# Normalised rows and lone-token rows made by GpSimd instead of VectorE in the long and segment stages

## The chip, the cores and the metric

One Trainium2 chip, one core. The time is device microseconds of one execution of the whole kernel, as the median of several executions.

## What is computed

A small decoder of two layers over x of shape (8, 128, 128): a gated recurrence, a rotary cross attention and a routed feed-forward of 16 experts plus shared ones; then layer 1: a self attention over all tokens ("long"), a self attention among the tokens of the same segment ("segment"), a fusion of both, an attention to given keys with a mask, and a second routed feed-forward. The part around the change, cut to its core:

```python
n = layernorm(x)                                   # (x - mean) / sqrt(var + eps)
long = mha(n, lt_w_in, lt_b_in, lt_w_out, lt_b_out, 16)
seg = argmax(n @ protos.T)                          # one of 8 segments per token
short = mha(n, st_w_in, st_b_in, st_w_out, st_b_out, 16, mask=same_segment(seg))
short = where(tokens_in(seg) > 1, short, n)         # a token alone in its segment keeps its row
x = x + concat(long, short) @ fus_w.T + fus_b
```

## The kernel before

Each engine has an instruction stream of its own, written out by hand and tied to the others by semaphores. The attentions run as a software pipeline over pairs of sequences. A pair goes through three stages: as `r` its projections and the first stacks are made, as `p` its scores and their maxima, as `q` its weighting and division. One call of `stage(r, p, q, nxt, late, ...)` on every engine is one step, so that three pairs are in work at once. `attention_de` (L327) takes the order long 0, segment 0, long 1, segment 1, ... segment 3, then four given pairs. A segment pair uses the same two sequences, and so the same normalised rows `xn`, as the long pair before it.

The normalised rows of the next long pair are prepared in the segment stage before it. VectorE computes mean and variance (`norm_stats`, L1334), GpSimd the reciprocal root (`rsqrt`, L434), and VectorE makes `xn` (`norm_apply`, L1351, two instructions of line L1355) near the end of its stage. Ahead of that it calls `alone` (L1513) for the segment pair: two instructions on 128x2 elements (L1517, L1518) give flags "alone" and "not alone", and two (L1521) give `lone_x`, the rows of tokens that are alone. `alone` reads the `xn` that `norm_apply` then overwrites, hence the wait on `d_lx` between them. `short_rows` (L1561) reads flags and rows three stages after the segment pair entered, for the pair that is then called `late`.

What follows the two in VectorE's stream is the next stage's `maxima` (L1438): reductions L1442 of the scores in PSUM, first those of half 0, then half 1. TensorE's next stage is: transposed scores of the pair in `q`, half 1 (`scores_T`); the stack of the pair in `p` (`stack_T`, waits for GpSimd's `split_low`); the two transposes of `xn` (`normed`, L976, L819); `scores` of `p`, half 1; `scores_T` of `q`, half 0, which waits for the maxima of half 0 since it overwrites their bank; then `inputs`, the projections, which need ScalarE's copy of the transposes (`evac_xT`, L603). GpSimd's stage is: `copy_values` of `p`; `split_high` and `split_low` of `r` for sequence 0; `copy_values`; `rsqrt`; then `split_high` and `split_low` for sequence 1 (L512 to L532). Its next stage begins with `copy_values` (L493) again.

Only three segment stages have a long pair behind them. The fourth has a given pair behind it, whose rows VectorE goes on making at another place.

Of the kernel before, what the change touches and what calls it, by code (L numbers as in the profile page):

```python
# [44 lines left out]
ALU = mybir.AluOpType  # L45
# [12 lines left out]
LN_STEPS = 2  # L58
# [17 lines left out]
def one(ap):  # L76

    return ap.rearrange("p a n -> p (a n)")


def program(nc, A, out):
    ctx = ExitStack()
    with ctx:
# [6 lines left out]
        def sem(name):  # L90
# [4 lines left out]
        xn = sb("xn", [128, B, D])  # L95
# [3 lines left out]
        mv = sb("mv", [128, B, 2])  # L99
        ln_var = sb("ln_var", [128, HALF])  # L100
        minus_half = sb("minus_half", [128, HALF])
        rstd = sb("rstd", [128, B])
# [54 lines left out]
        lone = sb("lone", [128, 2, 2, 2])  # L157
        lone_x = sb("lone_x", [128, 2, 2, D])
        seg_m = sb("seg_m", [128, 2, 4])
# [65 lines left out]
        wait_held, wait_held_p = sem("wait_held"), sem("wait_held_p")  # L225
# [5 lines left out]
        ln_stats, ln_step, xn_done, xnT_ps, xnT_sb, x_done, x_end = (  # L231
            sem(n) for n in ("ln_stats", "ln_step", "xn_done", "xnT_ps", "xnT_sb", "x_done", "x_end"))
# [30 lines left out]
        LN_B, LN_C, LN_D, LN_F = 2, 6, 8, 16  # L263
# [79 lines left out]
        def seq(b):  # L343

            return one(x_all[:, bass.ds(b, 1), :]) if not isinstance(b, int) else x_all[:, b, :]
# [87 lines left out]
        def _(pool):  # L433
# [91 lines left out]
            def split_low(r, s):  # L525
                q_all, k_all, _ = stacks_of(r)
                qq, kk, _ = parts(r, s)
                qs = q_all[:, s, :].rearrange("p (h c) -> p h c", c=SLOT)
                ks = k_all[:, s, :].rearrange("p (h c) -> p h c", c=SLOT)
                pool.wait_ge(u_hi, r.n + s + 1)  # L530
                pool.tensor_tensor(qs[:, :, 16:24], heads(qq), qs[:, :, 0:8], ALU.subtract)
                pool.tensor_tensor(ks[:, :, 8:16], heads(kk), ks[:, :, 0:8], ALU.subtract).then_inc(u_lo, 1)  # L532

            def stage(r, p, q, nxt=None, late=None, ahead=None, last=None):
                if p:
                    copy_values(p, 0)
                if r:
                    if r.kind == "segment":
                        segment_rows(r)
                    split_high(r, 0)  # L540
                    split_low(r, 0)
                if p:
                    copy_values(p, 1)
                if ahead:
                    rsqrt(ahead, 4, at=4)
                if nxt and nxt.kind != "given":
                    rsqrt((LN_B if nxt.kind == "cross" else LN_D) + nxt.norm, 2)
                if r:
                    split_high(r, 1)
                    split_low(r, 1)  # L550
                if nxt and nxt.kind == "given":
                    at = slot_of(nxt)
                    rsqrt(LN_D + nxt.norm, 2, at=at)
                    pool.wait_ge(e_any, 3 * nxt.i + 3)
                    pool.tensor_tensor(rstd_any[:, at:at + 2], rstd[:, at:at + 2], mask_any[:, :, 1], ALU.mult)\
                        .then_inc(e_q, 1)
                if r and r.kind == "cross" and r.i:
                    weights_low(r.i - 1, r.i - 1)
                if r and r.kind == "given" and r.i >= 2:
                    weights1_low(r.i - 2, r.i - 2)  # L560
# [772 lines left out]
        def _(dve):  # L1333
# [17 lines left out]
            def norm_apply(first, count, group, at=0, scale=rstd):  # L1351

                dve.wait_ge(ln_step, LN_STEPS * group + LN_STEPS)
                for k in range(count):
                    dve.tensor_scalar(xn[:, at + k, :], seq(first + k), mv[:, at + k, 0:1],  # L1355
                                      scale[:, at + k:at + k + 1], ALU.subtract, ALU.mult).then_inc(xn_done, 1)
# [26 lines left out]
            for b in range(B):  # L1383
                op = dve.tensor_copy(mix_rep[:, b, :].rearrange("p (n c) -> p n c", n=NS),
                                     mix_e[:, b, :].unsqueeze(2).to_broadcast([128, NS, D // NS]))
# [124 lines left out]
                dve.wait_ge(d_lx, 9 * i + 6)  # L1510
                dve.tensor_reduce(seg_m[:, :, 2], seg_cnt[:, :, :], X, ALU.add).then_inc(d_lx, 1)

            def alone(p):  # L1513

                i = p.i
                dve.wait_ge(d_lx, 9 * i + 7)
                dve.tensor_scalar(lone[:, i % 2, :, 0], seg_m[:, :, 2], 1.0, None, ALU.is_equal)  # L1517
                dve.tensor_scalar(lone[:, i % 2, :, 1], seg_m[:, :, 2], 1.0, None, ALU.not_equal).then_inc(d_lx, 1)  # L1518
                dve.wait_ge(d_lx, 9 * i + 8)
                for s in range(2):  # L1520
                    op = dve.tensor_scalar(lone_x[:, i % 2, s, :], xn[:, s, :], lone[:, i % 2, s, 0:1], None, ALU.mult)  # L1521
                op.then_inc(d_lx, 1)

            def masks_given(p):

                i = p.i
# [33 lines left out]

            def short_rows(q):  # L1561
                dve.wait_ge(d_long, q.i + 1)
                for s in range(2):
                    op = dve.scalar_tensor_tensor(short[:, s, :], bk4[:, 256 + 128 * s:384 + 128 * s],
                                                  lone[:, q.i % 2, s, 1:2], lone_x[:, q.i % 2, s, :], ALU.mult,
                                                  ALU.add)
                op.then_inc(d_short, 1)
# [118 lines left out]
            def stage(r, p, q, nxt=None, late=None, ahead=None, last=None):  # L1686
                if p:
                    maxima(p, 0, 0)
                if r and r.kind == "given":
                    dve.wait_ge(e_q, r.i + 1)  # L1690
                    norm_apply(2 * r.i, 2, LN_D + r.norm, at=slot_of(r), scale=rstd_any)
                if p:
                    maxima(p, 0, 1)
                if r and r.kind == "cross":
                    rotate(r, 0)
                if r and r.kind == "cross" and not p:
                    add_read(1)
                    dve.wait_ge(x_done, 2)
                if r and r.kind == "segment":
                    counts(r)  # L1700
                if q:
                    normalise(q, 0)
                if late:
                    short_rows(late)
                if nxt and nxt.kind != "given":
                    norm_stats(2 * nxt.i, 2, (LN_B if nxt.kind == "cross" else LN_D) + nxt.norm)
                if ahead:
                    if ahead == LN_C:
                        dve.wait_ge(x_done, 4)
                    else:  # L1710
                        dve.wait_ge(x_end, 2)
                    norm_stats(0, 4, ahead, at=4)
                if last:
                    low_part(last, 0)
                    clamp(last, 0)
                if last == LN_F:
                    route1_scores(0)

                if p:
                    maxima(p, 1, 0)  # L1720
                if last == LN_C:
                    route_scores(0)
                if p:
                    maxima(p, 1, 1)
                if r and r.kind == "given":
                    inputs_given(r, q)
                if r and r.kind == "cross":
                    rotate(r, 1)
                if r and r.kind == "long":
                    inputs_segment(segment(r.i))  # L1730
                if q:
                    normalise(q, 1)
                if last == LN_C:
                    route_pairs(0)
                if last == LN_F:
                    route1_weights(0)
                if ahead:
                    norm_apply(0, 4, ahead, at=4)
                if late:
                    outputs(late)  # L1740
                if nxt and nxt.kind == "given":
                    masks_given(nxt)
                    dve.wait_ge(x_done, OUT_D + nxt.i + 1)
                    norm_stats(2 * nxt.i, 2, LN_D + nxt.norm, at=slot_of(nxt))
                if r and r.kind == "segment":
                    alone(r)
                if nxt and nxt.kind != "given":
                    if r and r.kind == "segment":
                        dve.wait_ge(d_lx, 9 * r.i + 9)
                    norm_apply(2 * nxt.i, 2, (LN_B if nxt.kind == "cross" else LN_D) + nxt.norm)  # L1750
                if q and q.kind in ("cross", "given"):
                    outputs(q)
                if last:
                    if last == LN_C:
                        dve.wait_ge(x_done, 5)
                    else:
                        dve.wait_ge(x_end, 3)
                    early_stats(4, 2)
# [195 lines left out]
```

## Time and profile before

| | us |
|---|---|
| median of 3 runs | 479.72 |
| lowest, highest | 477.74, 481.43 |
| the profiled execution | 484.09 |
| its span, first to last instruction | 482.3 |
| TensorE busy | 428.6 (89%) |
| VectorE busy | 363.8 (75%) |
| ScalarE busy | 279.9 (58%) |
| GpSimd busy | 165.3 (34%) |

Busy times are those of the span of the profiled execution. The span leaves out some 1.8 us before the first and after the last instruction. The long and segment stages lie between 197.7 and about 300 us of it. Busy shares do not say which engine sets the time: for that the chain of waits and the timeline at the place of the change are read.

### The profile page before, as it was taken

How to read it: one execution, taken by the hardware profiler on the slowest of the kernel's cores; microseconds unless marked ns; L12 is line 12 of the kernel's file. 1: busy time of each engine (PE TensorE's matmuls, PEld its weight loads, DVE VectorE, ACT ScalarE, POOL GpSimd, SP SyncE). 2: the span in 40 equal slices, each digit the busy share in tenths (PEclk: the TensorE clock that was granted, in tenths of full speed). 3: DMA queues.
4: the chain of work that ended last, by engine and by line, in shares of the span. 5: the costliest groups of instructions: out<-in, count | busy, mean ns of one | idle time of the engine just before them, and what ended most of it. 6: DMA issues, size and time to landing. Idle time of an engine off the chain costs nothing.

```text
span 482.3 us, 12495 instructions
## 1 busy us (share of the span) xinstructions
PE 428.6 (89%) x4765; PEld 268.3 (56%) x4765; DVE 363.8 (75%) x910; ACT 279.9 (58%) x431; POOL 165.3 (34%) x297
## 2 busy tenths in 40 slices
PE   8997988869769999879899998889879699999996
PEld 3554555535336666446566665544444357767775
DVE  3856566858898888665788988657777575999995
ACT  2515436552647777267476766536554577777763
POOL 6124223302358887443433434124441011211110
PEclk9999579997999999988799998879999999999999
DMA  8000000010011123000000000010100001221101
GB/s 274 2 1 11 24 14 22 25 51 21 18 33 50 49 71 109 2 1 23 14 24 23 25 23 23 23 34 24 37 18 18 23 7 38 58 77 44 44 2 45
DMA packets 18293, 17.20 MB, mean 36 GB/s; under 512 B 2490, under 2 KB 16706, under 8 KB 18242
## 3 DMA queue, kind: packets, MB, share of 16 engines
q1 hardware_dynamic: 18100, 16.45, 11.1%
q8 instruction: 34, 0.56, 0.5%
q14 instruction: 15, 0.12, 0.1%
q10 hardware_dynamic: 144, 0.07, 0.0%
HBM read 11.79 MB, written 0.52 MB: 26 GB/s over the span
## 4 chain that ended last, share of the span: by engine, by line
PE 63%; DVE 20%; ACT 8%; issue 4%; POOL 2%; DMA 2%; SPq 0%; DVEq 0%; POOLq 0%; ACTq 0%
PE bk L952 6%; PE sc L899 6%; DVE smax L1442 4%; ACT probs L647 3%; PE bk L1293 3%; PE bk L1283 3%; PE bk L1285 3%; PE sc L1133 3%; PE sc L1135 3%; PE sc L1134 3%; PE bk L932 3%; PE bk L1017 2%; PE bk L998 2%; PE bk L824 2%; DVE gated L1788 2%
## 5 line engine op out<-in xcount | busy, mean ns | idle before, releaser
L1442 DVE TENSOR_REDUCE smax<-sc 128x8 f32<-128x1024 f32 x64 | 77.8, 1218 | 45.4 <-PE sc L899 45.3
L647 ACT ACTIVATE probs<-sc 128x1024 f32<-128x1024 f32 x64 | 65.5, 1028 | 28.3 <-PE sc L899 27.6
L1776 DVE SCALAR_TENSOR_TENSOR x_all<-bk,comb,x_all 128x128 f32<-128x128 f32 x192 | 53.7, 342 | 1.4 <-PE bk L1293 1.3
L568 POOL TENSOR_TENSOR gated_lo<-gated,gated_hi 128x512 f16<-128x512 f32 x36 | 41.8, 1161 | 28.1 <-ACT gated_hi L743 26.4
L778 ACT ACTIVATE probs<-sc,w 128x512 f32<-128x512 f32 x64 | 40.8, 686 | 16.5 <-PE sc L1135 16.5
L952 PE MATMUL bk<-probs,v_pad 128*32 128x128 f32 x1024 | 45.7, 303 | 3.2 <-ACT qkv L653 2.7
L1854 DVE TENSOR_TENSOR p_lo<-probs,p_hi 128x1024 f16<-128x1024 f32 x32 | 38.4, 1223 | 2.9 <-ACT p_hi L785 2.4
L666 ACT ACTIVATE qmT<-bk 128x512 f16<-128x512 f16 x32 | 19.1, 597 | 33.9 <-PE bk L936 33.9
L476 POOL TENSOR_TENSOR w_lo<-w,w_hi 128x1024 f16<-128x1024 f32 x8 | 18.0, 2250 | 60.4 <-ACT w_hi L643 60.4
L662 ACT ACTIVATE qkT<-bk 128x1024 f16<-128x1024 f16 x32 | 32.7, 1022 | 8.1 <-PE bk L878 8.1
L743 ACT ACTIVATE gated_hi<-gated 128x512 f16<-128x512 f32 x36 | 22.7, 630 | 24.7 <-DVE gated L1788 24.6
L1457 DVE RECIPROCAL inv_sum<-num_sum 128x128 f32<-128x128 f32 x32 | 30.3, 946 | 8.7 <-DMA num_sum<-weighted_sb 8.6
L952 PEld LDWEIGHTS bk<-probs,v_pad 128*32 128x32 f32 x1024 | 26.8, 117 | 15.1 <-issue 10.7
L899 PE MATMUL sc<-qkT 24*128 24x128 f16 (+1 forms) x512 | 27.0, 227 | 8.0 <-ACT probs L647 7.9
L1242 PE MATMUL bk<-w_hi,gated_hi 128*128 128x128 f16 x144 | 26.0, 219 | 8.7 <-issue 3.8
L899 PE MATMUL sc<-qmT,qkT 32*128 32x128 f16 x512 | 26.8, 227 | 4.2 <-DVE smax L1442 3.4
L1283 PE MATMUL bk<-w_hi,p_hi 128*128 128x128 f16 x256 | 30.3, 219 | 0.0
L1285 PE MATMUL bk<-w_lo,p_hi 128*128 128x128 f16 x256 | 30.3, 219 | 0.0
L512 POOL CAST q_stack<-qkv 128x256 f16<-128x256 f32 x16 | 6.4, 401 | 68.1 <-PE bk L936 29.3
L899 PEld LDWEIGHTS sc<-qkT 24*128 24x128 f16 (+1 forms) x512 | 15.8, 96 | 22.6 <-issue 19.4
L439 POOL TENSOR_SCALAR ln_var<-mv 128x2 f32<-128x2 f32 (+1 forms) x18 | 4.5, 250 | 67.0 <-DVE mv L1343 66.8
L1133 PE MATMUL sc<-xT_hi,w_hi 128*128 128x512 f16 x64 | 24.8, 387 | 2.0 <-DVE xT_lo L1573 2.0
(256 smaller groups left out, 1098.2 us busy)
## 6 DMA issues: line engine op xcount, KB each, us to landing
w<-in_w SPq DMA_DIRECT2D x8, 514.0 KB, 3.4
num_sum<-weighted_sb SPq DMA_DIRECT2D x64, 64.0 KB, 2.1
w<-in_w SPq DMA_DIRECT2D x18, 192.0 KB, 2.4
wd<-in_wd SPq DMA_DIRECT2D x1, 644.0 KB
x_all<-in_x SPq DMA_DIRECT2D x2, 256.0 KB, 3.6
ctxT<-in_ctx_t SPq DMA_DIRECT2D x4, 128.0 KB, 3.2
ctx_tok<-in_ctx SPq DMA_DIRECT2D x4, 128.0 KB, 2.5
mask_in<-in_mask SPq DMA_DIRECT2D x4, 128.0 KB, 3.0
```

Source lines behind the costliest of these rows:

```text
L568: pool.tensor_tensor(gated_lo[:, k % DEPTH, :], gated[:, k % DEPTH, :], gated_hi[:, k % DEPTH, :], ALU.subtract).then_inc(c_glo, 1)
L647: act.activation(probs[:, n % 2, half, :], sc[half][:, :], ACT.Exp, scale=HD ** -0.5).then_inc(u_exp, 1)
L662: act.activation(qkT[:, n % 3, :, :].rearrange("p a b -> p (a b)"), bk7h, ACT.Copy).then_inc(u_qkT, 1)
L778: act.activation(hid[:, k % 2, fc, :], (bank_a, bank_b, bank_c, bank_d)[fc], ACT.Gelu, bias=w1[:, k // 2, 1024 + fc:1025 + fc]).then_inc(f ...
L899: mm = pe.matmul(sc[half][:, jj * 512 + g * 128:jj * 512 + (g + 1) * 128], stationary(r, g), moving(r, g), start=not mask, stop=True, skip ...
L952: mm = pe.matmul(WEIGHTED[32 * g:32 * g + 32, 128 * half:128 * half + 128], v_pad[:, s, 2 * g + half, 32 * jj:32 * jj + 32], probs[:, s, h ...
L1133: pe.matmul(bank, w1_hi[:, slot, c], xT_hi[:, t], start=True, stop=False)
L1283: pe.matmul(dst, hid_hi[:, h, fc, t], w1_hi[:, slot, c], start=b == 0 and fc == 0, stop=False, skip_group_check=True)
L1285: pe.matmul(dst, hid_hi[:, h, fc, t], w1_lo[:, slot, c], start=False, stop=False, skip_group_check=True)
L1442: dve.tensor_reduce(smax[:, s, 8 * half:8 * half + 8], sc[half][:, :].rearrange("p (h k) -> p h k", k=S), X, ALU.max).then_inc(u_max, 1)
L1776: op = dve.scalar_tensor_tensor(x_all[:, bb, :], (bk4, bk5)[k % 2][:, b * 128:(b + 1) * 128], w, x_all[:, bb, :], ALU.mult, ALU.add)
L1854: dve.tensor_tensor(hid_lo[:, k % 2, fc, :], hid[:, k % 2, fc, :], hid_hi[:, k % 2, fc, :], ALU.subtract).then_inc(f_lo, 1)
```

## The change

`alone` and, for long pairs, `norm_apply` leave VectorE's stage and are written behind GpSimd's last `split_low` of the stage. GpSimd waits for the count of the segment (`d_lx`), and for its own `rsqrt`. The second flag is made with "greater than 1" instead of "not equal 1"; counts are at least 1. VectorE's `norm_apply` remains for cross pairs. `short_rows` gets a wait for GpSimd's rows.

```diff
--- before.py
+++ after.py
@@ -531,6 +531,24 @@
                 pool.tensor_tensor(qs[:, :, 16:24], heads(qq), qs[:, :, 0:8], ALU.subtract)
                 pool.tensor_tensor(ks[:, :, 8:16], heads(kk), ks[:, :, 0:8], ALU.subtract).then_inc(u_lo, 1)
 
+            def alone(p):
+
+                i = p.i
+                pool.wait_ge(d_lx, 9 * i + 7)
+                pool.sem_inc(wait_held_p, 1)
+                pool.tensor_scalar(lone[:, i % 2, :, 0], seg_m[:, :, 2], 1.0, None, ALU.is_equal)
+                pool.tensor_scalar(lone[:, i % 2, :, 1], seg_m[:, :, 2], 1.0, None, ALU.is_gt).then_inc(d_lx, 1)
+                pool.wait_ge(d_lx, 9 * i + 8)
+                for s in range(2):
+                    op = pool.tensor_scalar(lone_x[:, i % 2, s, :], xn[:, s, :], lone[:, i % 2, s, 0:1], None, ALU.mult)
+                op.then_inc(d_lx, 1)
+
+            def norm_apply(p):
+                pool.wait_ge(ln_step, LN_STEPS * (LN_D + p.norm) + LN_STEPS)
+                for s in range(2):
+                    pool.tensor_scalar(xn[:, s, :], seq(2 * p.i + s), mv[:, s, 0:1], rstd[:, s:s + 1], ALU.subtract,
+                                       ALU.mult).then_inc(xn_done, 1)
+
             def stage(r, p, q, nxt=None, late=None, ahead=None, last=None):
                 if p:
                     copy_values(p, 0)
@@ -548,6 +566,12 @@
                 if r:
                     split_high(r, 1)
                     split_low(r, 1)
+                if r and r.kind == "segment":
+                    alone(r)
+                    if nxt and nxt.kind == "long":
+                        pool.wait_ge(d_lx, 9 * r.i + 9)
+                if nxt and nxt.kind == "long":
+                    norm_apply(nxt)
                 if nxt and nxt.kind == "given":
                     at = slot_of(nxt)
                     rsqrt(LN_D + nxt.norm, 2, at=at)
@@ -1510,17 +1534,6 @@
                 dve.wait_ge(d_lx, 9 * i + 6)
                 dve.tensor_reduce(seg_m[:, :, 2], seg_cnt[:, :, :], X, ALU.add).then_inc(d_lx, 1)
 
-            def alone(p):
-
-                i = p.i
-                dve.wait_ge(d_lx, 9 * i + 7)
-                dve.tensor_scalar(lone[:, i % 2, :, 0], seg_m[:, :, 2], 1.0, None, ALU.is_equal)
-                dve.tensor_scalar(lone[:, i % 2, :, 1], seg_m[:, :, 2], 1.0, None, ALU.not_equal).then_inc(d_lx, 1)
-                dve.wait_ge(d_lx, 9 * i + 8)
-                for s in range(2):
-                    op = dve.tensor_scalar(lone_x[:, i % 2, s, :], xn[:, s, :], lone[:, i % 2, s, 0:1], None, ALU.mult)
-                op.then_inc(d_lx, 1)
-
             def masks_given(p):
 
                 i = p.i
@@ -1560,6 +1573,7 @@
 
             def short_rows(q):
                 dve.wait_ge(d_long, q.i + 1)
+                dve.wait_ge(d_lx, 9 * q.i + 9)
                 for s in range(2):
                     op = dve.scalar_tensor_tensor(short[:, s, :], bk4[:, 256 + 128 * s:384 + 128 * s],
                                                   lone[:, q.i % 2, s, 1:2], lone_x[:, q.i % 2, s, :], ALU.mult,
@@ -1742,12 +1756,8 @@
                     masks_given(nxt)
                     dve.wait_ge(x_done, OUT_D + nxt.i + 1)
                     norm_stats(2 * nxt.i, 2, LN_D + nxt.norm, at=slot_of(nxt))
-                if r and r.kind == "segment":
-                    alone(r)
-                if nxt and nxt.kind != "given":
-                    if r and r.kind == "segment":
-                        dve.wait_ge(d_lx, 9 * r.i + 9)
-                    norm_apply(2 * nxt.i, 2, (LN_B if nxt.kind == "cross" else LN_D) + nxt.norm)
+                if nxt and nxt.kind == "cross":
+                    norm_apply(2 * nxt.i, 2, LN_B + nxt.norm)
                 if q and q.kind in ("cross", "given"):
                     outputs(q)
                 if last:
```

## Rows read from the trace of the kernel before

**Rows 1.** The page, part 4: the chain that ended last, shares by engine.
```profile
PE 63%; DVE 20%; ACT 8%; issue 4%; POOL 2%; DMA 2%; SPq 0%; DVEq 0%; POOLq 0%; ACTq 0%
```
**Rows 2.** Busy time by window: the long and segment stages; columns engine busy us, clock, DMA.
```profile
197.70:300.00 102.30, 92.09 (x1288) 58.84 (x1286) 78.11 (x177) 66.44 (x97) 38.29 (x107) 0.93 0.06 19
```
**Rows 3.** Who waited for whom in 197 to 300 us: total us, times, longest.
```profile
PE sc L899 <- ACT probs L647: 6.3, 11, 1.5
...
PE sc L899 <- DVE smax L1442: 2.3, 4, 1.2
```
**Rows 4.** Groups by shape, VectorE: busy us, mean ns, then idle before and releaser.
```profile
L1355 DVE TENSOR_SCALAR xn<-x_all,mv,rstd 128x128 f32<-128x128 f32 x40 | 11.9, 354 | 2.5 <-POOL rstd L441 2.4
...
L1521 DVE TENSOR_SCALAR lone_x<-xn,lone 128x128 f32<-128x128 f32 x8 | 1.9, 285 | 0.1
...
L1517 DVE TENSOR_SCALAR lone<-seg_m 128x2 f32<-128x2 f32 x4 | 1.1, 267 | 0.0
...
L1518 DVE TENSOR_SCALAR lone<-seg_m 128x2 f32<-128x2 f32 x4 | 0.6, 157 | 0.0
```
**Rows 5.** Timeline, second segment stage into third long: start, duration, engine, line, [idle before].
```profile
245.55 0.47 POOL L532 TENSOR_TENSOR k_seg<-qkv,k_seg 128x128 f16<-128x128 f32 x1
...
246.15 0.48 DVE L1521 TENSOR_SCALAR lone_x<-xn,lone 128x128 f32<-128x128 f32 x2
...
246.67 0.60 DVE L1355 TENSOR_SCALAR xn<-x_all,mv,rstd 128x128 f32<-128x128 f32 x2
...
247.16 0.49 PE L819 MATMUL bk<-ident,xn 128*128 128x128 f32 x2
...
247.19 2.45 DVE L1442 TENSOR_REDUCE smax<-sc 128x8 f32<-128x1024 f32 x2
...
247.97 0.40 PE L899 MATMUL sc<-qkT 30*128 30x128 f16 x8 [0.32 <-ACT probs L647]
248.08 0.39 ACT L603 ACTIVATE xnT<-bk 128x256 f32<-128x256 f32 x1
...
248.55 0.23 PE L899 MATMUL sc<-qmT,qkT 32*128 32x128 f16 x2 [0.18 <-DVE smax L1442]
```
**Rows 6.** Timeline, TensorE, the same wait one segment later (third into fourth long).
```profile
273.17 0.40 PE L899 MATMUL sc<-qmT,qkT 32*128 32x128 f16 x8 [0.18 <-DVE smax L1442]
```
**Rows 7.** Groups by shape, GpSimd: what its nearest kinds of instruction take.
```profile
L441 POOL TENSOR_TENSOR rstd<-ln_var,minus_half 128x2 f32<-128x2 f32 x12 | 8.7, 723 | 1.0
L493 POOL COPY v_pad<-qkv 128x128 f32<-128x128 f32 x24 | 7.3, 302 | 11.8 <-issue 11.5
...
L531 POOL TENSOR_TENSOR q_seg<-qkv,q_seg 128x128 f16<-128x128 f32 x8 | 3.5, 433 | 0.7
...
L439 POOL TENSOR_SCALAR ln_var<-mv 128x2 f32<-128x2 f32 x12 | 2.8, 231 | 29.6 <-DVE mv L1343 29.6
```
**Rows 8.** Timeline, GpSimd, its next split after the second segment stage.
```profile
250.74 0.40 POOL L512 CAST q_stack<-qkv 128x256 f16<-128x256 f32 x1 [4.40 <-ACT qkv L658]
```
**Rows 9.** Timeline, first segment stage into second long, three engines.
```profile
218.20 0.43 POOL L532 TENSOR_TENSOR k_seg<-qkv,k_seg 128x128 f16<-128x128 f32 x1
...
219.26 1.23 DVE L1442 TENSOR_REDUCE smax<-sc 128x8 f32<-128x1024 f32 x1 [1.79 <-PE sc L899]
...
220.84 0.39 PE L819 MATMUL bk<-ident,xn 128*128 128x128 f32 x2
```
**Rows 10.** Timeline, fourth segment stage into the first given pair.
```profile
294.71 0.48 POOL L532 TENSOR_TENSOR k_seg<-qkv,k_seg 128x128 f16<-128x128 f32 x1
...
296.98 0.50 DVE L1521 TENSOR_SCALAR lone_x<-xn,lone 128x128 f32<-128x128 f32 x2
...
297.19 0.40 PE L899 MATMUL sc<-qkT 30*128 30x128 f16 x8 [0.66 <-ACT probs L647]
...
298.75 0.61 PE L899 MATMUL sc<-qmT,qkT 32*128 32x128 f16 x8 [1.16 <-DVE smax L1442]
```
**Rows 11.** Busy time by window: a stretch at low granted clock, and the hand-over of rows 5.
```profile
234.00:241.00 7.00, 7.00 (x77) 4.20 (x73) 4.55 (x12) 2.81 (x5) 2.07 (x7) 0.55 0.00 0
...
246.40:249.00 2.60, 2.10 (x36) 1.45 (x35) 2.56 (x6) 2.19 (x4) 0.00 (x0) 1.00 0.17 50
```

## The prediction

> **What bounds the kernel now.** I read the chain that ended last first: TensorE holds 63% of it, VectorE 20%, GpSimd 2% [rows 1]. Then the windows over the long and segment stages: in 102.3 us TensorE is busy for 92.1, VectorE for 78.1, GpSimd for 38.3 [rows 2]. So VectorE has little room and GpSimd much, but only the waits tell what relief of VectorE is worth. There TensorE's scores wait for VectorE's maxima 2.3 us in all, four times, and for ScalarE's exponentials 6.3 us [rows 3]. The four waits for maxima add up to the most that a faster VectorE can remove directly; of them 0.18 us lies at the hand-over from the second segment stage to the third long pair [rows 5], 0.18 us at the next [rows 6], 1.16 us at the last segment stage [rows 10]. The fourth is elsewhere, in a stage without moved work. At the first segment stage none shows: VectorE itself then sits idle for 1.79 us, waiting for TensorE [rows 9].
>
> **What leaves VectorE.** Three times two `xn` (354 ns each), four times two `lone_x` (285 ns) and four pairs of flags (267 and 157 ns) [rows 4]: 3 x 0.71 + 4 x 0.57 + 4 x 0.42 = 6.1 us by single durations. Overlapped as they run, lone_x takes 0.48 and xn 0.60 us a time [rows 5], so about 5.3 us. If all of it lay on the path the kernel would be 1.1% faster. It does not, so each hand-over is worked out.
>
> **What GpSimd takes.** The trace has no GpSimd tensor_scalar on 128x128. Its small one, 128x2, takes 231 ns [rows 7]; that is the price of each flag. For the large ones, the copy of 128x128 f32 is the lower bound, 302 ns; a two-input subtraction takes 433 ns; and the two-element power, 723 ns, is the dearest instruction of the stage and my upper bound [rows 7]. A tensor_scalar reads one tensor like the copy but does arithmetic, for `xn` two steps. I take 0.36 us, between copy and subtraction and nearer to the copy.
>
> The Trainium skill (GPSIMD Engine Reference, sections 3 and 4.1) speaks against such a move for two-input work, which it puts at about twice VectorE's time, and calls one-input work roughly line-rate. Here the subtraction's 433 ns [rows 7] is what the trace has for two inputs; by the page's factor of two on 354 ns [rows 4] an `xn` would be an estimated 0.71 us, by its one-input remark 0.35 us. The slow case stands below as a rival with its price from rows alone.
>
> **Second and third hand-over.** GpSimd ends its split at 245.55 + 0.47 = 246.02 [rows 5]. Behind it come two flags (2 x 0.23), a semaphore wait, two `lone_x`, another wait, two `xn`. With d for each large one and about 0.1 us of overlap between neighbours, as VectorE's pairs show (2 x 0.354 in 0.60), the second `xn` ends at about 246.4 + 4d. Today it ends at 246.67 + 0.60 = 247.27, and TensorE's transposes at 247.16 already sit close behind: two of them take 0.49 us here and 0.39 us where `xn` was ready long before [rows 5, 9]. So `xn` is nearly on the path already, and GpSimd, starting 0.13 us ahead of VectorE's lone_x, must not be much slower. The three cases:
> - d = 0.30: `xn` at 247.6. The next scores on TensorE start at 247.97 because of ScalarE's exponential [rows 5]; they need about 0.2 us behind the last `xn`, so 247.8 is early enough. VectorE's first reduction no longer starts at 247.19 but a good microsecond earlier, and the 0.18 us wait vanishes: -0.18.
> - d = 0.43: `xn` at 248.1, scores at 248.3, `scores_T` at 248.7 against 248.55: +0.15. ScalarE's copy of the transposes follows `xn` by 0.4 us, so 248.5 against 248.08: +0.4. The projections wait for the copy, so the loss is 0.15 to 0.4.
> - d = 0.72: `xn` at 249.3, scores 249.5, `scores_T` 249.9: +1.4, and the copy at 249.7: +1.6.
>
> With d = 0.36 `xn` is there at 247.85 and scores at 248.05; `scores_T` is even slightly early and the copy 0.2 late. I take +0.1 us, and twice, as the next hand-over has the same pattern with the same 0.18 us wait [rows 6]: +0.2. What VectorE gives back buys nothing more here: its second reduction needs the scores of 247.97, which end at 248.37, and its first one ends at about that moment today (two take 2.45 us from 247.19) [rows 5]. The late thing after the change is `xn`.
>
> Queued behind the moved work on GpSimd are `copy_values` and the next split. That split waits 4.40 us for ScalarE until 250.74 [rows 8], and with two microseconds more of work GpSimd is still there first; this cover hides about 2 us in the middle case and would be gone only beyond 4.4. The moved step issues no DMA, and SP's queue is not touched. The new wait in `short_rows` is for rows made two stages earlier: nothing.
>
> **First hand-over.** GpSimd's split ends at 218.20 + 0.43 = 218.63. The same sum (0.4 + 4d) gives `xn` at 220.5 with d = 0.36, 220.75 with 0.43, 221.9 with 0.72. TensorE's transposes start at 220.84 [rows 9]. Nothing in the first two cases, about +0.7 in the last after ScalarE's cover. VectorE had 1.79 us to spare, so there is no gain either.
>
> **Last hand-over.** Only `alone` moves. GpSimd's split ends at 294.71 + 0.48 = 295.19 and about 1.2 us of `alone` fits before its `rsqrt`, which needs statistics that VectorE finishes at about 296.8. On VectorE flags and lone_x end at 296.98 + 0.50 = 297.48, and the reduction behind them keeps TensorE waiting for 1.16 us until 298.75 [rows 10]. Without them the reduction starts about 0.6 us earlier. VectorE's next work, the given rows and the second reduction, hangs on GpSimd's root and hardly moves, so TensorE meets it sooner; I count -0.4 of the 0.6 (bounds 0, if GpSimd's accesses slow VectorE's statistics, and -0.6).
>
> **Sum.** +0.2 - 0.4 = -0.2 us. The profiled execution of 484.09 (span 482.3) would become 483.9; it was 4.4 us above the median of 479.72, so the forecast for the median is 479.5 us. Bounds: -0.18 x 2 - 0.6 = -1.0 and 1.6 x 2 + 0.7 = +3.9. I call 1% (4.8 us) what a measurement of this kernel can tell from no change.
>
> **Rivals.**
> - A, GpSimd is slow: d from 0.55 on, where the copy of the transposes is late by a microsecond. Against it the 433 ns even of two inputs [rows 7]; for it the pow row, which shows that an operation can be dear. At d = 0.72: 2 x 1.5 + 0.7 - 0.4 = +3.3, so 482.9 us.
> - B, slower through TensorE's clock. The stretch 234 to 241 us ran at a granted 0.55, near the lower level of 1.2 GHz, with TensorE busy all 7.0 us, just behind idle waits; the hand-over of rows 5 ran at 1.00 with 0.5 us idle in 2.6 [rows 11]. Such a stretch costs up to 7.0 x (1 - 0.55) = 3.1 us. If `xn` comes late by half a microsecond, TensorE's idle time there doubles to about 1 us, and the clock may fall: +3.1 once, 482.6 us, or twice, 485.7. I put the point from which it decides at d = 0.5, where that idle time has doubled; the trace does not show where the point is, only that 0.5 us idle there left the clock at 1.00.
> - C, faster: at the last hand-over two idle waits, 0.66 and 1.16 us [rows 10], precede slow matmuls (8 in 0.61 instead of 0.40 us). If cutting 0.6 us of them keeps the clock at 2.4 GHz, up to another 3 us is won: -0.6 - 3 gives 476.1 us. Against it: VectorE's second reduction remains late, and TensorE would idle there instead.
> - D, nothing at all: both lie under cover, 479.7 us; within the measurement this is the forecast.
>
> **How the numbers follow.** Forecast with D: 0.70. A 0.08, B 0.10, C 0.12. The range takes in the forecast's bounds of d up to 0.5 and reaches to A and most of C: 477.0 to 483.0. Faster by over 1% (below 474.9) only if C is joined by something else: 0.04. Slower by over 1% (above 484.5): B twice, or A with B: 0.06. Within 1%: 0.90.
>
> **What the profile after would show.** GpSimd's instructions on 128x128 for `xn` and `lone_x` with a mean near 0.36 us; VectorE busy about 6 us less, GpSimd 6 us more; at the second and third hand-over TensorE's waits for `smax` gone and a wait for GpSimd's `xn` in front of the transposes in their place; at the last one the 1.16 us wait at about 0.55. The prediction is wrong if the mean is above 0.5 us, or if the granted clock differs in stretches of several microseconds around these places.

## The result: 2.5 to 3% slower, and the profile after

The changed kernel took 491.99 us (median of 4), the kernel before beside it 480.58 us (median of 4): ratio 1.025, interval 1.019 to 1.031. A second comparison of the same two kernels gave 491.73 (5 runs) against 478.52 us (16 runs): ratio 1.032, interval 1.021 to 1.042. The forecast of 479.5 us and its range up to 483.0 were both missed, on the slow side. Stretches at the low TensorE clock come and go even in parts that no edit touches, so that the kernel before alone reached from 473.0 to 493.6 us in the 66 executions on record beside the experiments. Ratios and intervals are those of the fast executions (within 1.5% of the fastest of the same kernel), medians those of all; by the means of all executions the changed kernel (9, 491.9 us) is 2.4% above the kernel before (66, 480.2 us). Lengths of a section inside the profiles are therefore read beside the medians.

The page of the changed kernel: busy shares, and the chain that ended last.

```profile
span 489.9 us, 12503 instructions
...
PE 430.7 (88%) x4765; PEld 268.0 (55%) x4765; DVE 358.5 (73%) x888; ACT 281.0 (57%) x431; POOL 175.9 (36%) x319
...
PE 62%; DVE 15%; ACT 7%; POOL 6%; issue 6%; DMA 2%; SPq 0%; DVEq 0%; POOLq 0%; ACTq 0%
```

VectorE lost 5.3 us of busy time, as worked out. GpSimd gained 10.6, not the 6 I expected. Its share of the chain went from 2% [rows 1] to 6%. The groups by shape of the changed kernel, GpSimd, in 197 to 320 us (busy us, mean ns, idle before):

```profile
L543 POOL TENSOR_SCALAR lone_x<-xn,lone 128x128 f32<-128x128 f32 x8 | 4.8, 603 | 0.4
L549 POOL TENSOR_SCALAR xn<-x_all,mv,rstd 128x128 f32<-128x128 f32 x6 | 4.7, 792 | 0.3
L539 POOL TENSOR_SCALAR lone<-seg_m 128x2 f32<-128x2 f32 x4 | 0.9, 232 | 0.3
```

An `xn` takes 792 ns where VectorE needs 354, a `lone_x` 603 ns where VectorE needs 285 [rows 4]. The `xn` is beyond the 723 ns that I had taken for the upper bound; both are beyond the 500 ns from which the prediction called itself wrong. Who waited for whom in 197 to 310 us (total us, times, longest):

```profile
PE bk L843 <- POOL xn L549: 4.9, 6, 1.5
...
PE sc L923 <- DVE smax L1466: 1.3, 2, 0.8
```

The waits for maxima shrank from 2.3 us [rows 3] to 1.3, and a wait of 4.9 us for `xn` came in. The second hand-over in the timeline of the changed kernel, which answers to rows 5:

```profile
244.67 0.47 POOL L532 TENSOR_TENSOR k_seg<-qkv,k_seg 128x128 f16<-128x128 f32 x1
...
245.74 1.19 POOL L543 TENSOR_SCALAR lone_x<-xn,lone 128x128 f32<-128x128 f32 x2
...
247.04 1.57 POOL L549 TENSOR_SCALAR xn<-x_all,mv,rstd 128x128 f32<-128x128 f32 x2
247.98 0.40 PE L843 MATMUL bk<-ident,xn 128*128 128x128 f32 x1 [1.54 <-POOL xn L549]
...
248.66 0.47 PE L843 MATMUL bk<-ident,xn 128*128 128x128 f32 x1 [0.28 <-POOL xn L549]
...
249.72 1.23 DVE L1466 TENSOR_REDUCE smax<-sc 128x8 f32<-128x1024 f32 x1 [3.73 <-PE sc L923]
...
250.04 1.65 PE L1041 MATMUL bk<-wd,xnT 128*128 128x384 f32 x2
```

The second `xn` ends 3.47 us after the split, at 248.61; before it was 1.25 us (247.27 less 246.02 [rows 5]). The order is as predicted, TensorE idles for `xn`, and the relieved VectorE idles for 3.73 us because TensorE is late. The last line shows the other half of the loss: the same two projections took 0.91 us in the kernel before, at a clock of 1.00, and take 1.65 us here. Those projections in the timeline of the kernel before, and windows (columns as in rows 11), first its own:

```profile
249.03 0.91 PE L1017 MATMUL bk<-wd,xnT 128*128 128x384 f32 x2
...
247.00:249.00 2.00, 1.50 (x25) 0.95 (x22) 2.00 (x4) 2.00 (x4) 0.00 (x0) 1.00 0.22 66
249.00:255.00 6.00, 5.64 (x88) 3.64 (x88) 4.68 (x9) 5.03 (x9) 1.93 (x5) 1.00 0.09 25
```

And the changed kernel, in the same windows and behind the first hand-over:

```profile
247.00:249.00 2.00, 0.74 (x2) 0.32 (x2) 0.00 (x0) 0.31 (x1) 1.82 (x3) 0.76 0.11 33
249.00:255.00 6.00, 6.00 (x64) 3.29 (x67) 3.83 (x8) 3.30 (x5) 1.61 (x4) 0.51 0.01 3
...
221.00:227.20 6.20, 6.20 (x61) 3.17 (x55) 3.74 (x6) 3.02 (x5) 1.59 (x4) 0.50 0.01 3
```

Behind the wait TensorE is granted half the clock (1.2 GHz) for about six microseconds, with no idle time in them. A stretch of this kind follows each of the three hand-overs; the third is shorter (278.2 to 282.3 us at 0.58). The stretch behind the first is not a net loss in these two profiles: the kernel before has one of its own a little later, at 234 to 241 us [rows 11], where the changed kernel runs at 1.00. The Trainium skill (TensorE: Matmul & The Clock Gate, What's actually happening) says that the clock is gated by how busy TensorE has been, at two levels only; the trace agrees as to the levels.

**The section measured.** From the late projection of a segment pair to the transposes of `short` two stages later lies exactly one hand-over. Timeline, TensorE, kernel before:

```profile
241.03 0.65 PE L1066 MATMUL bk<-aoT,wd 128*128 128x256 f32 x2
...
253.02 0.39 PE L1078 MATMUL bk<-ident,short 128*128 128x128 f32 x2
265.64 0.65 PE L1066 MATMUL bk<-aoT,wd 128*128 128x256 f32 x2
...
277.64 0.39 PE L1078 MATMUL bk<-ident,short 128*128 128x128 f32 x2
```

Changed kernel:

```profile
240.16 0.65 PE L1090 MATMUL bk<-aoT,wd 128*128 128x256 f32 x2
...
256.05 0.39 PE L1102 MATMUL bk<-ident,short 128*128 128x128 f32 x2
268.69 0.65 PE L1090 MATMUL bk<-aoT,wd 128*128 128x256 f32 x2
...
283.66 0.39 PE L1102 MATMUL bk<-ident,short 128*128 128x128 f32 x2
```

Second hand-over 12.0 us before, 15.9 after; third 12.0 and 15.0. Between them nothing changed: 12.6 us in both. These two lengths serve as the measure for every experiment below.

The last hand-over gained, though less than forecast. Changed kernel, TensorE, answering to rows 10:

```profile
304.22 0.40 PE L923 MATMUL sc<-qmT,qkT 32*128 32x128 f16 x8 [0.53 <-DVE smax L1466]
...
307.00 0.61 PE L960 MATMUL bk<-ident_h,q_seg 128*128 128x128 f16 x4 [1.26 <-DVE q_seg L1475]
```

The wait for the maxima fell from 1.16 to 0.53 us, and TensorE met the work behind VectorE's second reduction instead, 1.26 us. From late projection to transposes it was 14.36 us (290.26 to 304.62) and is 14.09 (296.36 to 310.45): 0.27 us won.

### The profile page after: what moved, and what is told of

Same layout as the page of the kernel before. It is cut to its first block, busy times and chain, and to the rows that moved or that the text cites. A ratio compares the mean times of both kernels' runs of the same rounds, so it can differ in the third digit from the quotient of the medians.

```text
span 489.9 us, 12503 instructions
## 1 busy us (share of the span) xinstructions
PE 430.7 (88%) x4765; PEld 268.0 (55%) x4765; DVE 358.5 (73%) x888; ACT 281.0 (57%) x431; POOL 175.9 (36%) x319
## 4 chain that ended last, share of the span: by engine, by line
PE 62%; DVE 15%; ACT 7%; POOL 6%; issue 6%; DMA 2%; SPq 0%; DVEq 0%; POOLq 0%; ACTq 0%
PE bk L976 6%; PE sc L923 5%; PE bk L1317 3%; PE bk L1307 3%; PE bk L1309 3%; ACT probs L671 3%; PE sc L1157 3%; PE sc L1158 3%; PE sc L1159 3%; DVE smax L1466 3%; PE bk L956 2%; PE bk L1041 2%; PE bk L848 2%; PE bk L1022 2%; PE sc L875 2%
## 5 line engine op out<-in xcount | busy, mean ns | idle before, releaser
L923 PEld LDWEIGHTS sc<-qkT 24*128 24x128 f16 (+1 forms) x512 | 15.9, 98 | 21.8 <-issue 18.4
```

Of the source, the lines that this page charges most:

```text
L923: mm = pe.matmul(sc[half][:, jj * 512 + g * 128:jj * 512 + (g + 1) * 128], stationary(r, g), moving(r, g), start=not mask, stop=True, skip ...
```

## The experiments

Theory 1: `xn` is late because GpSimd's four large instructions ahead of the transposes are slow, and their place is the fault. Theory 2: only GpSimd's own `xn` hurts. Theory 3: the longer GpSimd instructions disturb others wherever they stand. Theories 1a and 1b ask whether the slow-clock stretches follow from the wait or are chance.

**The same kernel again.**

> The changed kernel once more, beside the kernel before on one chip: all theories expect about +11 us (ratio 1.02 to 1.03). In its profile GpSimd's two-scalar xn instructions take 0.79 us and lone_x 0.60 us each, the first transposes of the second and third hand-over wait about 1.5 us for them, and slow-clock stretches follow.

491.73 us against 478.52, ratio 1.032 (1.021 to 1.042). The loss repeats. The waits for `xn` show again at the third hand-over, 1.55 and 0.39 us, and its length is 14.9 us (269.05 to 283.98). At the second they are 1.02 and 0.39; it is 17.1 us long (239.36 to 256.41), as it begins inside another stretch at half clock.

**Only flags and lone_x on GpSimd.**

```diff
-                if nxt and nxt.kind == "long":
-                    norm_apply(nxt)                      # GpSimd
...
+                if nxt and nxt.kind != "given":
+                    if r and r.kind == "segment":
+                        dve.wait_ge(d_lx, 9 * r.i + 9)   # VectorE, at its old place
+                    norm_apply(2 * nxt.i, 2, (LN_B if nxt.kind == "cross" else LN_D) + nxt.norm)
```

> Only the flags and lone_x are made by GpSimd; xn is again VectorE's, behind a wait for GpSimd's lone_x. Theory 1 (xn is late because the GpSimd instructions in front of the transposes are slow, 0.45 + 1.19 us here): xn ends about 1.1 us later than before at the second and third hand-over, and the maxima behind it on VectorE are late too: +3 to +6 us. Theory 2 (it is only GpSimd's xn, 2 x 0.79 us, that hurts): within 1 us of before.

Timeline at the second hand-over of this kernel:

```profile
244.38 1.20 POOL L543 TENSOR_SCALAR lone_x<-xn,lone 128x128 f32<-128x128 f32 x2
...
245.61 0.60 DVE L1375 TENSOR_SCALAR xn<-x_all,mv,rstd 128x128 f32<-128x128 f32 x2 [2.12 <-POOL lone_x L543]
246.10 0.49 PE L839 MATMUL bk<-ident,xn 128*128 128x128 f32 x2 [1.03 <-DVE xn L1375]
...
247.49 0.61 PE L919 MATMUL sc<-qmT,qkT 32*128 32x128 f16 x8 [0.57 <-DVE smax L1462]
```

`xn` is late by a microsecond although VectorE makes it, and the maxima behind it are late as well. The second hand-over is 15.9 us long (238.79 to 254.65) with the clock at 0.55 in 247.0 to 254.6; the third, without a slow stretch, is 13.2 (267.28 to 280.49), so the wait itself costs 1.2 us. The median of five runs, 490.46 us (482.77 to 497.69), has no interval against the kernel before, but its lowest value lies above that kernel's median of 478.52. Theory 2 falls: this half of the change is harmful alone. Its loss reads larger than the +3 to +6 us expected, though five executions, at a mean granted clock of 0.939, do not fix its size.

**Only xn on GpSimd.**

```diff
-                    alone(r)                             # GpSimd
                     if nxt and nxt.kind == "long":
                         pool.wait_ge(d_lx, 9 * r.i + 9)
...
+                if r and r.kind == "segment":
+                    alone(r)                             # VectorE, at its old place
```

> Only xn is made by GpSimd; flags and lone_x are again VectorE's. Theory 1: GpSimd starts xn when VectorE's lone_x is done, at the time at which VectorE would have, and takes 1.57 instead of 0.60 us, so xn is late by 1.0 us: +2 to +5 us with the clock. Theory 2: nearly all of the +11 us.

Timeline, TensorE, second hand-over:

```profile
238.57 0.30 PE L842 MATMUL bk<-ident,xn 128*128 128x128 f32 x1 [0.38 <-POOL xn L549]
239.27 0.33 PE L842 MATMUL bk<-ident,xn 128*128 128x128 f32 x1 [0.39 <-POOL xn L549]
```

The waits are 0.77 us in all, the hand-overs 13.9 us (231.91 to 245.78, with a clock of 0.72 in part of it) and 12.7 us (258.42 to 271.10). The median is 480.64 us, ratio 1.012 with an interval from 0.998 to 1.026: in the expected direction, not certain. Of the two halves `alone` costs more: at full clock, in the third hand-over, 1.2 us against 0.7. In its timeline VectorE waits 2.12 us for GpSimd's `lone_x` and TensorE then 1.03 us for VectorE's `xn`; no run isolates that this chain of two waits is the reason.

**All of it on GpSimd, but earlier.**

```diff
+            if p.kind in ("long", "segment"):
+                return 2 * (p.i % 2)                     # slot_of: two places in xn
...
                     rsqrt((LN_B if nxt.kind == "cross" else LN_D) + nxt.norm, 2)
+                if nxt and nxt.kind == "long":
+                    norm_apply(nxt)                      # into the other place
...
                     alone(r)
-                    if nxt and nxt.kind == "long":
-                        pool.wait_ge(d_lx, 9 * r.i + 9)
-                if nxt and nxt.kind == "long":
-                    norm_apply(nxt)
```

> All moved work stays on GpSimd at its slow price, but long pairs use alternate slots of xn, so that the next pair's xn is made right behind the reciprocal root, in front of GpSimd's last split where it idles for 2 to 4 us, and lone_x stays behind the split with nobody waiting. Theory 1 (the place of the work, not its amount or a port conflict, costs the time): no wait of TensorE for xn, the 0.18 us waits for maxima gone too, within 1 us of before or up to 3 us faster. Theory 3 (the longer GpSimd instructions disturb VectorE or GpSimd's own next steps wherever they lie): stays 3 us or more above before.

Timeline, GpSimd, second segment stage, and one line of TensorE:

```profile
242.97 1.57 POOL L551 TENSOR_SCALAR xn<-x_all,mv,rstd 128x128 f32<-128x128 f32 x2 [0.19 <-POOL rstd L443]
245.13 0.40 POOL L514 CAST q_seg<-qkv 128x256 f16<-128x256 f32 x1 [0.58 <-ACT qkv L682]
...
247.43 1.19 POOL L545 TENSOR_SCALAR lone_x<-xn,lone 128x128 f32<-128x128 f32 x2
...
248.83 0.34 PE L923 MATMUL sc<-qkT 30*128 30x128 f16 x6 [0.44 <-ACT probs L671]
```

The two `xn` still take 1.57 us, now in time that GpSimd spent waiting, and it still waits 0.58 us for ScalarE behind them. The hand-overs are 12.0 us both (241.89 to 253.89, 266.16 to 278.15), TensorE waits for no `xn`, and the median of 12 runs is 478.03 us: ratio 1.0003, interval 0.996 to 1.005. Theory 3 falls: the same instructions at another place cost nothing that the interval shows. So does the hope behind a lighter VectorE: 5 us less work on it bought nothing that the total shows. TensorE's 0.18 us wait for the maxima [rows 5] is gone, but its wait for ScalarE's exponentials ahead of it is 0.44 us where it was 0.32, and the hand-over keeps its length.

**The changed kernel with filler ahead of the transposes.**

Filler is a row of matmuls whose results nobody reads.

```diff
                         pe.wait_ge(qkv_sb, 4 * r.i)
+                        keep_busy(bk5[:, :], 6)
```

> The changed kernel with six filler matmuls of 512 columns on TensorE in front of the transposes of the second to fourth long pair (about 1.3 us, nearly the 1.5 us that it idles there for GpSimd's xn). Theory 1a (the late xn costs its wait and, through the idle time, a slow-clock stretch behind it): waits remain, but the granted clock behind the second and third hand-over stays at 1.00, each of them is 1.5 to 3 us shorter than in the changed kernel, and the total falls by 4 to 8 us. Theory 1b (the wait alone costs the time; the slow stretches are chance): same total as the changed kernel or slightly more.

Timeline of the transposes, and a window behind the wait:

```profile
250.71 0.33 PE L843 MATMUL bk<-ident,xn 128*128 128x128 f32 x1 [0.17 <-POOL xn L549]
251.49 0.33 PE L843 MATMUL bk<-ident,xn 128*128 128x128 f32 x1 [0.45 <-POOL xn L549]
...
252.00:258.00 6.00, 5.51 (x100) 3.39 (x87) 4.74 (x9) 5.14 (x9) 1.94 (x5) 1.00 0.05 14
```

The filler does no useful work and `xn` is as late as ever, but the clock stays at 1.00 behind all three hand-overs. Both hand-overs are 13.85 us (242.96 to 256.81, 269.16 to 283.01): 1.85 us above before, and 2.0 and 1.1 below the changed kernel. The median of 11 runs is 482.51 us, ratio to before 1.0055 (1.001 to 1.010). The gain of 9.2 us on the 491.73 of the changed kernel (another comparison, whose kernel before read 478.52 against 479.36 here) is above the 4 to 8 expected. Theory 1b falls: a large part of the loss is clock, set off by the idle wait.

How large a part, two readings tell. In the profiles of the changed and the filled kernel the second and third hand-over are 6.9 and 3.7 us longer together than before, so that the filler gave back 3.2 of 6.9. For the total the record has the mean granted clock of every execution: 0.955 on average in the kernel before (66, from 0.921 to 0.973), 0.937 in the changed kernel (9, 0.928 to 0.945), 0.963 in the filled one (11, 0.942 to 0.976). A line through the 66 gives 3.7 us more for each 0.01 less. By this estimate 7 of the changed kernel's 12 us are clock, and 5 would remain at the clock of the kernel before; the filled kernel too is 5 us above it at equal clock. Its total is flattered, as it was granted more clock than the kernel before, and whether all of that comes of the filler is open: its profiled execution, at 488.91 us, has its low stretches at places without filler.

Does a slow stretch always follow a wait? The twelve profiles allow a count:

| TensorE's idle time | followed by a stretch at half clock |
|---|---|
| 0.75 to 1.94 us in two parts for GpSimd's `xn`, three hand-overs, changed kernel (three profiles) | 9 of 9 |
| the same hand-overs without a wait for `xn`: kernel before and two slots, with and without the filler of the last experiment (six profiles), and the kernel with filler in the wait (one) | 0 of 21 |
| 0.77 to 1.09 us at the second and third hand-over of the two halves | 2 of 4 |
| 0.66 and then 0.75 to 0.82 us, for exponentials and maxima between the first and the second hand-over (twelve profiles) | 7 of 12 |

So the waits of the changed kernel were followed by the low clock every time, others of 0.8 to 1.5 us some of the time, in the kernel before too: the same kernel has such a stretch in one execution and not in the next.

**What the instructions cost on GpSimd.** Added behind the last result (cut; in the kernel each form runs twice, and each instruction waits for the one before):

```diff
+            for width in (128, 512):
+                pool.tensor_copy(dst, src)
+                pool.tensor_scalar(dst, src, 0.5, None, ALU.mult)
+                pool.tensor_scalar(dst, src, 0.5, 2.0, ALU.subtract, ALU.mult)
+                pool.tensor_scalar(dst, src, mv[:, 0, 0:1], None, ALU.mult)
+                pool.tensor_scalar(dst, src, mv[:, 0, 0:1], rstd[:, 0:1], ALU.subtract, ALU.mult)
+                pool.tensor_tensor(dst, src, src, ALU.mult)
```

> The changed kernel with GpSimd instructions added behind its last result, one at a time, each waiting for the one before: copy, tensor_scalar with one and two constants, with one and two per-partition scalars, and a two-input product, on 128 and on 512 columns, twice each. Theory A (the per-partition scalars are dear, by a fixed setup): constants take about the copy's 0.30 us at 128 columns, one pointer 0.60, two 0.79, and the difference stays 0.3 and 0.5 us at 512 columns. Theory B (every tensor_scalar is dear per column): constants take 0.6 to 0.8 too, and all grow about four-fold at 512 columns. The added work lies behind the output of the kernel before and may add some microseconds to this run's time, which says nothing.

Groups by shape of the added instructions (busy us, mean ns):

```profile
L643 POOL TENSOR_SCALAR scratch<-x_all,mv,rstd 128x128 f32<-128x128 f32 x2 | 1.6, 795 | 0.2
L639 POOL TENSOR_SCALAR scratch<-x_all 128x128 f32<-128x128 f32 x2 | 1.3, 649 | 0.2
L641 POOL TENSOR_SCALAR scratch<-x_all,mv 128x128 f32<-128x128 f32 x2 | 1.2, 608 | 0.2
L637 POOL TENSOR_SCALAR scratch<-x_all 128x128 f32<-128x128 f32 x2 | 1.1, 537 | 0.2
L635 POOL COPY scratch<-x_all 128x128 f32<-128x128 f32 x2 | 0.6, 292 | 16.4 <-DVE x_all L1811 16.4
L645 POOL TENSOR_TENSOR scratch<-x_all 128x128 f32<-128x128 f32 x1 | 0.4, 400 | 0.1
...
L643 POOL TENSOR_SCALAR scratch<-x_all,mv,rstd 128x512 f32<-128x512 f32 x2 | 4.2, 2076 | 0.2
L639 POOL TENSOR_SCALAR scratch<-x_all 128x512 f32<-128x512 f32 x2 | 3.9, 1929 | 0.2
L637 POOL TENSOR_SCALAR scratch<-x_all 128x512 f32<-128x512 f32 x2 | 3.0, 1494 | 0.2
L645 POOL TENSOR_TENSOR scratch<-x_all 128x512 f32<-128x512 f32 x2 | 2.1, 1040 | 0.2
L635 POOL COPY scratch<-x_all 128x512 f32<-128x512 f32 x2 | 1.2, 614 | 0.1
```

By the difference of the two widths over 384 columns: copy 0.84 ns a column, two-input product 1.67, tensor_scalar with one step 2.49, with two 3.34 (2076 less 795). A per-partition scalar adds 71 ns (608 less 537), two of them 146 (795 less 649), with no growth at 512 columns for two (2076 against 1929 ns with constants). So theory B holds in the main and A only in the small: it is the kind of instruction that is dear, more than a two-input one, and not its pointers. The growth is 2.6 to 3.0 times for four times the columns, not four-fold, and a form with constants takes 0.54 or 0.65 us where 0.6 to 0.8 was expected.

**Filler at ScalarE's table load.** In the first segment stage TensorE idles 1.48 us for ScalarE in every kernel without filler there, while ScalarE loads a table (`ACT_TABLE_LOAD`, 1.28 us from 211.19 in the kernel before); in all eight profiles a stretch at half clock follows. Both the two-slot kernel and the kernel before got

```diff
+                if p and not q and p.kind == "long":
+                    keep_busy(bk6[:, :], 6)
                 if p:
                     scores(p, 1, 1)
```

> Two slots as before, and six filler matmuls in the first segment stage where TensorE waits 1.48 us for ScalarE's table load. If the clock falls because of that idle time, the stretch near 214 to 220 us runs at 1.00 instead of about 0.53, and the kernel is 2 to 4 us faster than the one before; if the clock there depends on something else, no change from before.

> The kernel before with the same six filler matmuls in the first segment stage. Clock theory: 2 to 3 us faster than before, the same as two slots with filler within 1 us. Otherwise no change.

Two slots with filler, TensorE in that stage:

```profile
207.54 1.46 PE L997 MATMUL bk<-ident_h 128*128 128x512 f16 x6
209.18 0.34 PE L923 MATMUL sc<-qkT 24*128 24x128 f16 x6 [0.18 <-ACT probs L671]
```

The idle time is down to 0.18 us, and in 204 to 222 us the clock is 1.00 in both filled kernels; in the profiles before and two-slot, where this stage comes 4 to 6 us later, it was 0.66 in 212 to 222 us. In the totals the two part: two slots with filler 475.27 us, ratio 0.995 (0.992 to 0.999); before with filler 478.04 us, ratio 0.999 (0.996 to 1.003). The expectation that both would gain alike was not met. A second comparison was to settle it:

> Two slots with filler once more: if its gain of 0.5% over the kernel before is real, its median is again 2 us or more below that of the kernel before, near 475 us; if it was chance, within 1 us of it.

> The kernel before with filler once more, on the same chip. If the moved work on GpSimd with two slots earns something of its own, this one is 1 us or more slower than two slots with filler; if only the filler earns, both are the same.

It gave 475.32 us, ratio 0.995 (0.990 to 1.0005), and 478.52 us, ratio 1.002 (0.997 to 1.007). Two slots with filler is the fastest version here, by about 0.5%, and reads the same in both comparisons, though the second interval just touches one. Taken together (23 executions each), the means are 476.2 and 479.5 us at a mean granted clock of 0.966 and 0.958: by the estimate above, 3.0 of the 3.3 us between them are clock. At equal clock both lie within 0.5 us of the kernel before. So no gain of the moved work's own is shown; why the two-slot kernel keeps more clock with the filler is open.

## Why the prediction was wrong, point by point

- **What GpSimd takes.** This is the first step that failed: "I take 0.36 us, between copy and subtraction and nearer to the copy". Measured 0.60 and 0.79 us. The reasoning, that an instruction reading one tensor is priced near the copy, does not hold on GpSimd: at 128 columns the one-step form takes 537 ns, the two-input product 400, the copy 292. The upper bound of 0.72 us from the power instruction was no bound either. The Trainium skill calls one-input work there roughly line-rate (GPSIMD Engine Reference, section 4.1). For this instruction, which reads one tensor, the runs do not agree: 2.1 and 2.2 times VectorE's 285 and 354 ns. That is nearer to the 1.96 times that the Trainium skill has for a two-input addition (the same page, section 3.1).
- **Second and third hand-over.** The sum was right in form. With the measured durations, 0.4 us for flags and waits plus 2 x 0.60 plus 2 x 0.79 is 3.2 us behind the split; it was 3.47. With the clock held, the filled kernel's hand-over is 1.85 us longer, a little above the +1.4 to 1.6 worked out for d = 0.72. With +0.1 forecast, the term was mis-sized by 1.75 us a time, nearly all of it from d.
- **First hand-over.** "Nothing in the first two cases": TensorE waited 0.78 and 0.39 us there, where +0.7 stood for the slow case.
- **Clock.** This is the second step that failed. Rival B had mechanism and price, up to 3.1 us a stretch, but counted one or two stretches at a chance of 0.10, as a thing apart from d. It is not apart: the late `xn` makes the idle time. Three stretches followed in each profile of the changed kernel, behind all three hand-overs. Held off by filler, the kernel is 9.2 us faster; by the estimate from the granted clocks about 7 us of the loss are clock. The added wait was in my own table: d = 0.72 meant 1.5 us of it.
- **Rival A**, priced at +3.3 us for d = 0.72, comes close to the filled kernel's +3.15 (482.51 less 479.36), but with some luck: that kernel was granted more clock than the kernel before, and at equal clock it is 5 us above it. The price was a little low, as at the hand-overs. A and B together are the result.
- **VectorE's relief.** Right: 5.3 us less busy, worth nothing at the first three hand-overs. The two-slot kernel shows it with the delay taken away, ratio 1.0003 (0.996 to 1.005).
- **Last hand-over.** -0.4 us forecast, -0.27 measured. VectorE's second reduction came next, as said.
- **GpSimd's queue.** Right: `copy_values` and the next split stayed under cover, with 3.49 us of waiting left before the split. At the hand-overs the loss came by `xn` and the clock behind it.
- **Range and chances.** The unknown price decided everything and had no row of its own kind; the range should have reached to A with B, at about 490 us, and slower by over 1% deserved far more than 0.06.

## What to carry to other kernels

When work moves to another engine, price it from a row of the same kind of instruction on that engine; without one, the nearest rows are no bounds, and the slow case belongs in the range with all that it sets off. Before moving work behind the last step of a stage, ask who needs it first: here a second place for `xn` let the same slow instructions run in GpSimd's idle time at no cost. A wait ahead of TensorE can cost more than its length, since the stretch behind it may run at half clock; look at the granted clock behind each new wait.

## What the runs showed of the hardware that was not expected

- On GpSimd a tensor_scalar is dearer than a two-input product on the same data: 537 against 400 ns at 128 columns, 1494 against 1040 at 512. Copy, two-input product, one step and two steps take 0.84, 1.67, 2.49 and 3.34 ns a column, nearly as 1 to 2 to 3 to 4.
- Idle waits of 0.75 to 1.94 us in front of the transposes were followed by a stretch at half clock in nine of nine cases, and so was the 1.48 us wait for ScalarE in eight of eight; with six idle matmuls in front, the stretch behind ran at 1.00 (three of three and four of four). Waits of 0.66 and 0.8 us close together were followed by one in seven of twelve.
- Filler in another 1.48 us wait raised the clock there and left the total of the kernel before unchanged within half a per cent: a slow stretch removed at one place was not simply a gain at the end. Its mean granted clock over 23 executions was 0.958, against 0.955 without the filler.
